# A recommender tower on one core: lookups, sums and turned lots in another order

### What is the reference?

```python
e = jnp.stack([tbl_0[ids[:, 0]], ..., tbl_38[ids[:, 38]]], axis=1)   # 1024 x 39 x 16
h = e
for W in (W0, W1):                                  # 128 outputs each
    h = jnp.einsum('bfd,bqd,hfq->bhd', e, h, W)
    outs.append(h)
z = jnp.sum(jnp.concatenate(outs, axis=1), axis=2)  # 1024 x 256
h = jnp.concatenate([z, dense_ctx], axis=1)
h = relu(h @ W_top1 + b_top1)
h = relu(h @ W_top2 + b_top2)
y = h @ W_top3
```

### What does the change do?

Four things are reordered; no computation is added or left out. On TensorE, tile 1's lookups go ahead of six of the eight context matmuls, and VectorE prepares their one-hot ids ahead of tile 0's last picks. VectorE copies two of tile 0's four turned lots. Chunk 0's fields are turned within its first layer (behind k = 4) and spread ahead of chunk 1's products, and its sums stand ahead of chunk 1's matmuls. Tile 2's four lots, all in chunk 1 of tile 1 before, take two places at the end of that chunk and two in the next, and their tripling moves from chunk 0 to chunk 1 of tile 1 in ScalarE's queue.

```diff
@@ -234,7 +234,9 @@
 
         def lot_slot(t, c, slot):
 
-            return slot if 1 <= t < TILES - 1 and c == 1 else None
+            if t == 1:
+                return {(1, 2): 0, (1, 3): 1, (2, 1): 2, (2, 2): 3}.get((c, slot))
+            return slot if 1 < t < TILES - 1 and c == 1 else None
 
         @block.sync
         def _(sp):
@@ -459,11 +461,12 @@
             for t in range(HOT_EARLY):
                 measure_first(t)
             act.wait_ge(ctx_loaded, 16 * 3)
-            for m in range(M1 // 128):
+            copy_given(0)
+            triple_part(0, False)
+            for m in range(1, M1 // 128):
                 copy_given(m)
-            triple_part(0, False)
             triple_part(0, True)
-            for lot in range(LOTS):
+            for lot in range(0, LOTS, 2):
                 copy_lot(0, lot, first_turned_ps[lot])
             for j in range(1, SOURCES + 1):
                 copy_selected(0, j)
@@ -492,6 +495,9 @@
                         relu_m2(t - 1)
                     elif c == 3:
                         copy_y(t - 1)
+                if t == 1 and c == 1:
+                    triple_part(t + 1, False)
+                    triple_part(t + 1, True)
                 for slot in (1, 2):
                     if lots[slot] is not None:
                         copy_lot(t + 1, lots[slot], work_ps[:, :])
@@ -505,10 +511,7 @@
                     copy_lot(t + 1, lots[3], work_ps[:, :])
                 if c == 1 and t >= 1:
                     relu_m1(t - 1)
-                if c == 0 and HOT_EARLY <= t + 1 < SPLIT_TILES:
-                    triple_part(t + 1, False)
-                    triple_part(t + 1, True)
-                elif c == 0 and SPLIT_TILES <= t + 1 < TILES:
+                if c == 0 and SPLIT_TILES <= t + 1 < TILES:
                     triple_rows(t + 1, 0)
                     triple_rows(t + 1, 1)
                 if c == 2 and t + 2 < TILES:
@@ -613,12 +616,14 @@
                 dve.tensor_tensor(pick8[:, HOT * t0:HOT * t1, :], one.to_broadcast([BT, many, DEEP8]),
                                   number.to_broadcast([BT, many, DEEP8]), ALU.is_equal).then_inc(hot_pick_ready, 1)
 
-            def first_eight(t):
+            def first_near_is_one(t):
                 dve.wait_ge(first_ids_loaded[t], 16)
-                digits(t, t + 1, 4 * t + 1)
+                digits(t, t + 1, (1, 2)[t])
                 near_is_one(first_near[t], 0, HOT, DEEP8, 2 * t + 1)
                 near_is_one(first_near[t], HOT, HOT_FIRST, DEEP10, 2 * t + 2)
-                dve.wait_ge(hot_pick_ready, 4 * t + 1)
+
+            def first_eight(t):
+                dve.wait_ge(hot_pick_ready, (1, 2)[t])
                 for i in range(len(HOT_GROUPS)):
                     pick8_rows(t, i, len(groups_first) * t + i + 1, first_ps[i])
 
@@ -632,29 +637,37 @@
                     dve.wait_ge(hot_brought, count)
                     dve.tensor_tensor(within10[:, t, mine], ids_sb[:, t, low:high], bank[:, :, D * DEEP10],
                                       ALU.subtract).then_inc(hot_within, 1)
-                    dve.wait_ge(hot_within, 4 * t + 2 + i)
+                    dve.wait_ge(hot_within, 3 * t + 3 + i)
                     one = within10[:, t, mine].rearrange("p (f k) -> p f k", k=1)
                     number = hot_numbers_sb[:, 2:2 + DEEP10].rearrange("p (f k) -> p f k", f=1)
                     shape = [BT, many, DEEP10]
                     dve.tensor_tensor(pick10[:, t, mine, :], one.to_broadcast(shape), number.to_broadcast(shape),
                                       ALU.is_equal).then_inc(hot_pick_ready, 1)
-                    dve.wait_ge(hot_pick_ready, 4 * t + 2 + i)
+                    dve.wait_ge(hot_pick_ready, 3 * t + 3 + i)
                     pick_rows(t, low, high, DEEP10, bank[:, :, 0:D * DEEP10], pick10[:, t, mine, :], count)
 
             dve.wait_ge(numbers_loaded, 16)
+            first_near_is_one(0)
             first_eight(0)
+            first_near_is_one(1)
             first_ten(0)
             first_eight(1)
             first_ten(1)
             dve.wait_ge(w0_loaded, 32)
             dve.tensor_tensor(w0_sb[:, :, :], w0ab_sb, w0ba_sb, ALU.add).then_inc(w0_ready, 1)
+            for lot in range(1, LOTS, 2):
+                dve.wait_ge(turned, lot + 1)
+                dve.tensor_copy(x_sb[0][:, :].rearrange("p (b d) -> p b d", d=D)[:, :, LOT * lot:LOT * (lot + 1)],
+                                first_turned_ps[lot][0:ROWS, :].rearrange("p (d b) -> p b d", d=LOT))\
+                   .then_inc(turned_copied, 1)
+            multiply(0, range(STEPS))
             dve.wait_ge(own_loaded, 16)
-            multiply(0, range(STEPS))
+            spread_fields(0)
             for n in range(CHUNKS * TILES):
                 t, c = n // CHUNKS, n % CHUNKS
                 if n + 1 < CHUNKS * TILES:
                     multiply(n + 1, (0, 1))
-                if c % 2 == 0:
+                if c % 2 == 0 and n >= 1:
                     spread_fields(n // 2)
                 if n + 1 < CHUNKS * TILES:
                     multiply(n + 1, (2, 3, 4))
@@ -697,6 +710,9 @@
                         at = prods[0:rows_of(k), 0, k, 128 * g:128 * (g + 1)]
                         last = pe.matmul(gram_ps[:, g, 0:H], at, w0_sb[0:rows_of(k), k, :], start=(k == 0),
                                          stop=(k == NP - 1))
+                    if k == 4:
+                        pe.wait_ge(selected_copied, SOURCES)
+                        turn_x(0)
                 last.then_inc(h1t_ready, 1)
 
             def select_source(t, j):
@@ -834,10 +850,11 @@
             first_eight(0)
             first_ten(0)
             pe.wait_ge(ctx_loaded, 16 * 3)
-            for m in range(M1 // 128):
-                given(m)
+            given(0)
             first_eight(1)
             first_ten(1)
+            for m in range(1, M1 // 128):
+                given(m)
             pe.wait_ge(ident_loaded, 16)
             pe.wait_ge(given_copied, 2 * (M1 // 128))
             pe.wait_ge(hot_picked, len(groups_first) * (HOT_EARLY - 1) + 2)
@@ -853,22 +870,21 @@
             for n in range(CHUNKS * TILES):
                 t, c = n // CHUNKS, n % CHUNKS
                 hot, lots = hot_slots(t, c), [lot_slot(t, c, slot) for slot in range(LOTS)]
-                if n >= 1:
+                if n == 1:
+                    sum_d(0)
+                    layer1(1, 0)
+                elif n >= 2:
                     layer1(n, 0)
                     sum_d(n - 1)
-                if c % 2 == 0:
-                    if n >= 1:
-                        pe.wait_ge(spread_ready, n // 2)
+                if c % 2 == 0 and n >= 1:
+                    pe.wait_ge(spread_ready, n // 2)
                     if c == 2 and lot_slot(t, 1, LOTS - 1) is not None:
-                        pe.wait_ge(turned_copied, LOTS * (t + 2))
-                    if c == 0 and t < HOT_EARLY:
-                        pe.wait_ge(selected_copied, SOURCES * (t + 1))
+                        pe.wait_ge(turned_copied, LOTS * (t + 1) + lot_slot(t, 1, LOTS - 1) + 1)
+                    if n == CHUNKS:
+                        pe.wait_ge(selected_copied, SOURCES * 2)
                     turn_x(n // 2)
                 if lots[0] is not None:
-                    if hot_slots(t, c - 1):
-                        pe.wait_ge(hot_picked, hot_count(t + 1))
-                    if lots[0] >= 1:
-                        pe.wait_ge(turned_copied, LOTS * (t + 1) + lots[0])
+                    pe.wait_ge(hot_picked, hot_count(t + 1))
                     pe.wait_ge(spread_ready, n // 2 + 1)
                     turn_lot(t + 1, lots[0], work_ps)
                 if n == 3:
@@ -895,10 +911,11 @@
                             pe.wait_ge(hot_picked, hot_count(t) + slot - 1)
                         look_up8(hot_near, slot - 1, work_ps)
                     if lots[slot] is not None:
-                        if lots[slot] >= 1:
+                        if lots[slot] == 0:
+                            pe.wait_ge(hot_picked, hot_count(t + 1))
+                        else:
                             pe.wait_ge(turned_copied, LOTS * (t + 1) + lots[slot])
-                        else:
-                            pe.wait_ge(spread_ready, n // 2 + 1)
+                        pe.wait_ge(spread_ready, n // 2 + 1)
                         turn_lot(t + 1, lots[slot], work_ps)
                     if n == 3 and slot < 3:
                         if slot == 1:
```

### What did one profiled run look like?

The page is one execution under the profiler, slowest core; times in us unless marked ns, Lnnn a source line. Parts: engine busy times, 40 slices in busy tenths (PEclk is TensorE's granted clock), DMA queues, the critical chain, the costliest instruction groups (busy, mean ns, idle before and its releaser), DMA issues.

```text
span 436.0 us, 9558 instructions
## 1 busy us (share of the span) xinstructions
PE 417.6 (96%) x4184; PEld 392.0 (90%) x4184; DVE 193.1 (44%) x264; ACT 142.8 (33%) x191; POOL 243.3 (56%) x232
## 2 busy tenths in 40 slices
PE   0999899998999999999999999999999999999987
PEld 0765899698999999999999999999999999999977
DVE  1738663581356514680447324760468135533100
ACT  3464035314331333341332343232334232203211
POOL 5777787787777777787777777777700000000000
PEclk9957889999999999999999999999999999999999
DMA  7952530361163205620373116520460016200000
GB/s 242 383 181 56 164 92 8 99 194 20 40 191 113 56 8 150 185 57 8 80 193 96 33 16 184 146 54 8 126 186 21 2 51 198 80 2 2 2 0 2
DMA packets 20992, 40.62 MB, mean 93 GB/s; under 512 B 8062, under 2 KB 11877, under 8 KB 20822
## 3 DMA queue, kind: packets, MB, share of 16 engines
q1 hardware_dynamic: 13014, 36.71, 27.5%
q0 software_dynamic: 7296, 1.88, 4.5%
q10 hardware_dynamic: 640, 1.42, 0.9%
HBM read 13.62 MB, written 0.00 MB: 31 GB/s over the span
## 4 chain that ended last, share of the span: by engine, by line
PE 74%; POOL 18%; issue 5%; DMA 1%; ACT 1%; DVE 0%; POOLq 0%
PE h1t_ps L685 40%; POOL rows_sb L321 18%; PE top_ps L727 14%; PE gram_ps L717 7%; PE top_ps L744 3%; PE work_ps L781 3%; PE work_ps L800 2%; PE work_ps L792 2%; PE top_ps L737 1%; PE top_ps L736 1%; PE top_ps L751 1%; DMA rows_sb<-tbl,ids_sb 1%; DMA ids_sb<-ids 0%; PE h1t_ps L767 0%; ACT gram L354 0%
## 5 line engine op out<-in xcount | busy, mean ns | idle before, releaser
L321 POOL DMA_INDIRECT rows_sb<-tbl,ids_sb x228 | 243.1, 1066 | 71.8 <-issue 69.2
L685 PE MATMUL h1t_ps<-w_sb,prods 117*128 117x128 f32 x1736 | 214.3, 279 | 1.4 <-DVE prods L553 1.2
L685 PEld LDWEIGHTS h1t_ps<-w_sb,prods 117*128 117x128 f32 x1736 | 202.7, 193 | 6.7 <-issue 3.1
L553 DVE TENSOR_TENSOR prods<-source_sb,x_sb 117x512 f32<-117x512 f32 x64 | 59.1, 957 | 54.5 <-PE h1t_ps L685 42.8
L727 PE MATMUL top_ps<-gram,w_sb 128*128 128x128 f32 x624 | 71.1, 276 | 1.4 <-ACT gram L354 1.4
L727 PEld LDWEIGHTS top_ps<-gram,w_sb 128*128 128x128 f32 x624 | 70.3, 192 | 1.5 <-ACT gram L354 1.5
L553 DVE TENSOR_TENSOR prods<-source_sb 117x1024 f32<-117x1024 f32 x64 | 58.2, 951 | 0.0
L354 ACT ACTIVATE gram<-gram_ps 128x1280 f32<-128x1280 f32 x32 | 39.6, 1236 | 55.2 <-PE gram_ps L717 55.2
L343 ACT ACTIVATE h1t_sb<-h1t_ps 128x512 f32<-128x512 f32 x31 | 18.5, 597 | 97.3 <-PE h1t_ps L685 97.3
L576 DVE TENSOR_TENSOR m_sb<-top_ps,given_m 128x512 f32<-128x512 f32 x7 | 4.8, 692 | 78.1 <-PE top_ps L737 78.1
L717 PE MATMUL gram_ps<-spread,h1t_sb 32*128 32x80 f32 x1024 | 36.3, 278 | 0.7 <-ACT h1t_sb L343 0.7
(11 more groups left out here) (73 smaller groups left out, 268.1 us busy)
## 6 DMA issues: line engine op xcount, KB each, us to landing
source_sb<-x_sb SPq DMA_DIRECT2D x154, 156.0 KB
rows_sb<-tbl,ids_sb POOLq DMA_INDIRECT x228
hot_near<-hot_ids SPq DMA_DIRECT2D x6, 512.0 KB, 3.8
w_sb<-w SPq DMA_DIRECT2D x1, 2496.0 KB, 18.4
source_sb<-x_sb SPq DMA_DIRECT2D x22, 78.0 KB
prods<-hot_ids SPq DMA_DIRECT2D x2, 640.0 KB, 7.8
prods<-hot_ids SPq DMA_DIRECT2D x2, 512.0 KB, 9.2
hot_tab_sb<-hot_tab ACTq DMA_DIRECT2D x1, 644.0 KB, 10.7
```

The costliest lines, as they stand in the source:

```text
L321: pool.indirect_dma_start(rows_sb[t % 2][:, f, :], None, tables[f], bass.IndirectOffsetOnAxis(ap=ids_sb[:, t, f:f + 1], axis=0))\
L553: dve.tensor_tensor(to[0:ROWS, k:k + many, :], part[0:ROWS, low:low + many, :], one.to_broadcast([ROWS, many, CHUNK]), ALU.mult).then_inc( ...
L685: last = pe.matmul(h1t_ps[n % 2][:, g, :], at, w0_sb[0:rows_of(k), k, :], start=(k == 0), stop=(k == NP - 1))
```

### What were the times without the change?

| what | value |
|---|---|
| time, median of 3 runs (lowest, highest) | 437.9 us (436.78, 438.57) |
| the profiled execution's own time, and its span | 437.83 us, 436.0 us |
| TensorE matmuls busy, share of the span | 417.6 us, 96% |
| VectorE busy | 193.1 us, 44% |
| ScalarE busy | 142.8 us, 33% |
| GpSimd busy (gathers) | 243.3 us, 56% |
| the chain that ended last, by engine | PE 74%, POOL 18%, issue 5%, DMA 1%, ACT 1% |

### What was expected?

TensorE was taken to set the time from about 107 us on, sharing the lead before with GpSimd's gathers, VectorE and ScalarE; 437.9 - 2.0 - 1.1 + 3.3 = 438.1 us, no change, range 434.3 to 441.3.

### What happened to the run time?

Change in run time: +2.4%.

| | before | changed |
|---|---|---|
| time, median (lowest, highest) | 438.24 us (436.78, 440.77) | 449.66 us (447.36, 454.22) |
| ratio to before, 95% interval | | 1.0238 (1.0194 to 1.0281) |
| the profiled execution's span | 436.0 us | 448.0 us |

What follows compares the result with a forecast made beforehand.

Steps and rivals of the forecast that it cites:

- lookups ahead of context matmuls and shared copies: At the start: tile 1's lookups ahead of the context matmuls, together with the shared copies, bring little; counted as 0.
- Chunk 0's sums ahead of chunk 1: Start of chunk 1: the 1.17 us wait and about 1.7 us at low clock go, less about 0.9: gain 2.0 us.
- Tile 2's tripling no longer waited for: Tile 2's first lot, five microseconds later in the order, no longer waits for the last gather's tripling: gain 1.1 us.
- The stall at tile 2's chunk 0: Tile 2's last lot and source transfers come later, so matmuls on chunk 0's products stall: about 3.3 us added.
- slow case: Whole kernel: about 442 us if the stall also drops the clock and the start gives nothing; chance of slower 0.26.

### Why was the prediction wrong?

It forecast 438.1 us, no change, from 434.3 to 441.3 us, with a chance of 0.26 for slower; the kernel took 449.66 us against 438.24, a ratio of 1.0238 (1.0194 to 1.0281). The loss has two causes. ScalarE's new order made TensorE's first matmul of chunk 0 8.0 us late; two smaller gains left 4.5 us of that by chunk 6's sums. At tile 2's first chunk, whose transfers now start later, a wait and the half clock behind it cost 7.4 us more. With tile 2's lots put back the kernel took 441.31 us (before: 438.98). With the start's order put back, lookups and copies together, it took 443.78 us (before: 437.95).

- **The step that failed first: lookups ahead of context matmuls and shared copies counted as 0.** The reordering cost 8.0 us: chunk 0's first matmul moved from 42.60 to 50.57 us. The forecast reasoned that all context matmuls still stand ahead of tile 0's turns. It looked at TensorE's order and overlooked ScalarE's, where the change puts tile 0's tripling ahead of six copies of context results. ScalarE sat 7.09 us until 26.75 us for tile 0's gathers, TensorE's context matmuls waited 4.79 us for the banks that those copies free, and from 30.2 to 50.6 us TensorE's granted clock was at 0.50, the 1.2 GHz level. With the copies alone put ahead of the tripling again, tile 0's turns began at 35.09 instead of 38.89 us, chunk 0's first matmul at 43.66, and the kernel took 445.54 us. The shared copies added no wait to the change: the selections waited 0.88 us for VectorE's, and 0.94 us for ScalarE's in the kernel before. In the order of before the same gather wait was hidden: the copies ran through it until 28.5 us, and the tripling behind them waited for nothing. The Trainium skill says in "PSUM — Partial Sum Buffer", section "Engine vs sequencer instructions", that ScalarE's queue is strictly first in, first out; the trace agrees, with the second pair's matmuls done near 25.5 us and their copies held until 29.53 us.
- **Chunk 0's sums ahead of chunk 1: forecast 2.0 us, measured 1.4 to 2.3.** The wait of 1.17 us for products at the start of chunk 1 went, and one of 0.74 us for ScalarE's copy came, as forecast (0.9). From chunk 0's first matmul to chunk 1's sums the stretch fell from 21.5 to 19.2 us with the whole change, and to 20.1 us with the start's order put back. In the time of the kernel it couldn't be told from nothing.
- **Tile 2's tripling no longer waited for: forecast 1.1 us, measured 1.15.** The distance to the kernel before fell from 5.69 to 4.54 us between chunk 1's and chunk 6's sums. With the late start it would have gone without the move: with tile 2's lots put back there was no such wait either.
- **The stall at tile 2's chunk 0: the mechanism was right, the size too small.** The forecast was that tile 2's last lot, turned later, would make the source transfers, VectorE's products and the matmuls on them late, by 3.3 us. The transfers started at 129.16 instead of 116.32 us and the wait was 2.74 us, but the distance to the kernel before grew by 7.4 us. After the wait TensorE worked at half clock up to 150.5 us: the stretch from 138 us has a granted clock of 0.59. Two runs show that this belongs to the wait. With the lots alone moved, the kernel before took 444.20 us (438.98 without) and had a wait of 2.87 us with slow matmuls behind it. With 16 useless matmuls in the wait the clock stayed at 1.00 and the changed kernel took 446.32 us, 3.3 us less with more work; the stretch from chunk 6's sums to tile 3's lookups took 15.86 us, and 18.94 without them. The forecast had named the drop, but only for its slow case and with no such size. The Trainium skill tells of this in "TensorE: Matmul & The Clock Gate", section "HAM oscillation — how this bites in real kernels": a wait for a transfer can bring the slow clock back for the work that follows. The trace agrees, 2.74 us of idling and about 4.6 us lost behind it.
- **The range.** Its slow case, a stall with a clock drop and a start that gives nothing, was put at 442 us, above the range's own end of 441.3, and no case had a start that loses. What was missing was 8.0 us at the start and 4.1 us (7.4 less 3.3) at chunk 8; with them the sum would have come to 450.2 us.

What stays open: how much of the time from 30 to 50 us belongs to the clock alone. It moved between runs: in the run with only the lots put back, whose start has the same order, the first selections ran at full clock and chunk 0's sums began 2.0 us earlier. So did the start of before: with the lots alone moved, chunk 0's first matmul came at 40.18 us, and at 42.60 in the kernel before.

### What carries over to other kernels?

Moving work ahead in one engine's queue means reading every queue that frees its buffers: an item that waits for a late gather must not stand ahead of copies that another engine is waiting for. When a producer is moved later, follow the chain to its consumer (here lots, copies, 0.88 us per transfer, multiplies) and compare it with the consumer's due time; here transfers that started 8.3 us later against TensorE's own schedule, 12.84 less 4.54, ended in a wait of 2.74 us. Price a wait of TensorE with the half clock that may follow: here 2.74 us of idling became 7.4 us. Not every wait had this price: behind the one of 1.11 us in the kernel before the granted clock from 104 to 118 us was 1.00.

### What was not expected of the hardware?

In the kernel before, TensorE was busy for all of the ten microseconds from 22 to 32 us, first with context matmuls of 16 rows and then with lookups of 125, and its granted clock was 0.50; in the changed kernel the context matmuls stood at 0.50 from 30.2 to 38.9 us, with 7.20 us of 8.70 busy. Few rows alone don't settle it: in the kernel before the same matmuls ran at 1.00 from 17.5 to 21.5 us, and with ScalarE's copies put ahead of the tripling again at 1.00 from 24.3 to 29.0 us.

```profile
17.50:19.50 2.00, 2.00 (x6) 1.00 1.07 370
19.50:21.50 2.00, 2.00 (x5) 1.00 1.10 454
23.50:27.80 4.30, 4.30 (x7) 0.50 0.85 297
```

Filler matmuls whose result nobody reads paid for themselves: with 3.7 us of them in a wait the kernel was 3.3 us faster by the medians, and its stretch 3.1 us shorter in the traces.
